# Attention heads in pairs of 64 stack rows, with the row maximum written into the query stack by DMA

## What was changed

A head now has 64 stack rows: eight groups of eight instead of six. Two heads share the 128 partitions, and their matmuls are issued alternately on partitions 0 to 63 and 64 to 127, into different PSUM banks. Of the two new rows a head uses one partition each: ones on the key side, and on the query side the high and low part of the negative maximum, which ScalarE's queue writes for each step with two DMAs from `mt_sb`; the other partitions of those rows are zeroed by DMA. The `m_rows` matmuls and the memsets of the whole stack go away, the copy of the turned maximum moves from VectorE to ScalarE, and the order of TensorE's and ScalarE's work within a step is different. The diff, cut to its core:

```diff
-TERMS = 6
+TERMS = 8
+ROWS = TERMS * HD
 Q_TERMS = (0, 0, 0, 1, 1, 2)
 K_TERMS = (0, 1, 2, 0, 1, 0)
+FIRST_MAX = len(Q_TERMS)
+PIECES = 2 * len(Q_TERMS) + TERMS - FIRST_MAX
...
+        ones_dram = nc.dram_tensor("ones_rows", [P, P], BF16)
+        zeros_dram = nc.dram_tensor("zero_rows", [P, D], F32)
...
-        stack = big[:, :].bitcast(BF16).rearrange("p (c w h t) -> p c w h t", c=2, w=2, h=H)
+        stack = big[:, 0:8192].bitcast(BF16).rearrange("p (c w h t) -> p c w h t", c=2, w=2, h=H // 2)
...
-        m_rows = sb("m_rows", [P, H, P], BF16)
...
+        def zero_rows(n):
+            return bass.AP(zeros_dram.bitcast(BF16), 0, [[0, n], [0, H // 2], [1, CT]])
...
-                    sp.wait_ge(stacked[p], 192 * (n // 2))
+                    sp.wait_ge(stacked[p], 16 * PIECES * (n // 2))
                 for w in range(2):
                     sp.wait_ge(parts_made[p], 2 * (n // 2) + w + 1)
                     sp.dma_start(parts_dram[p][w].ap().rearrange("n d t -> d n t"), qkp[:, p, w, :, :]).then_inc(
                         parts_stored[p][w], 16)
+                if n == 0:
+                    sp.wait_ge(consts_stored, 16 * 2)
+                if n == NCH:
+                    sp.wait_ge(w1_copied, NB * SECTIONS)
                 if n in (0, 1, NCH, NCH + 1):
-                    sp.wait_ge((zeroed_0, zeroed_1)[p], 1 if n < NCH else 3)
+                    for r in range(FIRST_MAX, TERMS):
+                        sp.dma_start(stack[r:P:TERMS, p, 1, :, :], zero_rows(TERMS * 2)).then_inc(holes_cleared[p], 16)
+                    sp.wait_ge(holes_cleared[p], 16 * 2 * (1 + n // NCH))
+                    for b in range(2):
+                        r0 = ROWS * b + FIRST_MAX
+                        sp.dma_start(stack[r0:r0 + 2, p, 1, :, :], ones_dram.ap()[0:64, :]).then_inc(ones_placed[p], 16)
                 if n >= 2:
 
                     sp.wait_ge(st_ready, 2 * CB * (n - 1))
+                for r in range(FIRST_MAX, TERMS):
+                    sp.dma_start(stack[r:P:TERMS, p, 0, :, :], zero_rows(TERMS * 2)).then_inc(stacked[p], 16)
...
-                            pe.matmul(heads(dst), anti_b[:, :], bias_sb[:, 0, n, m0:m0 + 4, :], start=(n == 0),
+                            pe.matmul(heads(dst), anti_b[:, :], bias_sb[:, 0, n, 8 * half + b:8 * half + 8:2, :], start=(n == 0),
                                       stop=False, skip_group_check=True)
                     else:
                         row = causal_b[:, :] if s == 1 else mask_neg[:, g % NSEQ, :]
                         pe.matmul(heads(dst), ident_b[:, :], over(row, 4), start=True, stop=False,
                                   skip_group_check=True)
-                    for k in range(4):
-                        h = 8 * half + 4 * b + k
-                        mm = pe.matmul(dst[:, P * k:P * k + P], stack[:, p, 0, h, P * j:P * j + P],
-                                       stack[:, p, 1, h, P * j:P * j + P], start=False, stop=(k == 3),
+                for k in range(4):
+                    for b in range(2):
+                        r0, i = ROWS * b, 4 * half + k
+                        c0 = 512 * b + P * k
+                        mm = pe.matmul(bank[0][:, c0:c0 + P], stack[r0:r0 + ROWS, p, 0, i, P * j:P * j + P],
+                                       stack[r0:r0 + ROWS, p, 1, i, P * j:P * j + P], start=False, stop=(k == 3),
                                        skip_group_check=True)
                 mm.then_inc(s_ready, 1)
...
-                    m0 = 8 * half + 4 * b
                     if s == 0:
                         for n in range(3):
-                            pe.matmul(heads(dst), anti_b[:, :], bias_sb[:, 1, n, m0:m0 + 4, :], start=(n == 0),
+                            pe.matmul(heads(dst), anti_b[:, :], bias_sb[:, 1, n, 8 * half + b:8 * half + 8:2, :], start=(n == 0),
                                       stop=False, skip_group_check=True)
                     else:
 
                         row = causal_b[:, :] if s == 1 else mask_neg[:, g % NSEQ, :]
                         pe.matmul(heads(dst), row, over(ident_b[:, :], 4), start=True, stop=False,
                                   skip_group_check=True)
-                    for k in range(4):
-                        h = m0 + k
-                        pe.matmul(dst[:, P * k:P * k + P], stack[:, p, 1, h, P * j:P * j + P],
-                                  stack[:, p, 0, h, P * j:P * j + P], start=False, stop=False,
-                                  skip_group_check=True)
-                        mm = pe.matmul(dst[:, P * k:P * k + P], m_rows[:, h, :], mt_sb[:, g % 2, :], start=False,
-                                       stop=(k == 3), skip_group_check=True)
+                for k in range(4):
+                    for b in range(2):
+                        r0, i = ROWS * b, 4 * half + k
+                        c0 = 512 * b + P * k
+                        mm = pe.matmul(bank[1][:, c0:c0 + P], stack[r0:r0 + ROWS, p, 1, i, P * j:P * j + P],
+                                       stack[r0:r0 + ROWS, p, 0, i, P * j:P * j + P], start=False, stop=(k == 3),
+                                       skip_group_check=True)
                 mm.then_inc(st_ready, 1)
...
-                        pe.wait_ge(stacked[n % 2], 192 * (n // 2) + 192)
+                        pe.wait_ge(stacked[n % 2], 16 * PIECES * (n // 2 + 1))
...
-                    pe.wait_ge(mt_free, t)
-                    scores_t(t - 1, 0)
...
+                if g0 <= t - 2 < g1:
+
+                    g = t - 2
+                    p, j = g // CB % 2, g % CB
+                    pe.wait_ge(exp_done, 2 * g + 2)
+                    if g:
+                        pe.wait_ge(o_copied, g)
+                    pe.wait_ge(build_free, nbuild(g // CB, "v") + 1)
+                    for h in range(H):
+                        r, q = 32 * (h % 4), h // 4
+                        mm = pe.matmul(pb(4)[r:r + 32, P * q:P * q + P], vpad[:, p, j, h, :],
+                                       probs[g % 2][:, P * h:P * h + P], start=True, stop=True,
+                                       skip_group_check=True)
+                    mm.then_inc(av_done, 1)
                 if t < g1:
                     scores(t, 1)
                 if g0 <= t - 1 < g1:
-                    scores_t(t - 1, 1)
+                    if t - 1 in (0, CB, NSEQ, NSEQ + CB):
+                        pe.wait_ge(ones_placed[(t - 1) // CB % 2], 16 * 2 * (1 + (t - 1) // NSEQ))
+                    pe.wait_ge(m_placed, 32 * t)
+                    scores_t(t - 1, 0)
...
-                if g0 <= t - 2 < g1:
-
-                    g = t - 2
-                    p, j = g // CB % 2, g % CB
-                    pe.wait_ge(exp_done, 2 * g + 2)
...
+                if g0 <= t - 1 < g1:
+                    scores_t(t - 1, 1)
...
-                act.activation(probs[g % 2][:, 1024 * half:1024 * half + 1024], bank[1][:, :], ACT.Exp,
-                               scale=score_scale[:, s:s + 1]).then_inc(exp_done, 1)
+                act.activation(
+                    probs[g % 2][:, 1024 * half:1024 * half + 1024].rearrange("p (k b q) -> p b k q", b=2, q=P),
+                    bank[1][:, :].rearrange("p (b k q) -> p b k q", b=2, q=P), ACT.Exp, scale=score_scale[:, s:s + 1]).then_inc(exp_done, 1)
...
-                if g0 <= t - 1 < g1:
-                    exp_of(t - 1, 0)
...
-                    exp_of(t - 1, 1)
-                build_at(last, t, 1, lambda *b: build_act(act, *b))
                 if g0 <= t - 2 < g1:
                     g = t - 2
                     act.wait_ge(av_done, g + 1)
                     if g >= 2:
                         act.wait_ge(ot_ready, g - 1)
                     act.copy(osb[g % 2][:, :], pb(4)).then_inc(o_copied, 1)
+                if g0 <= t - 1 < g1:
+                    exp_of(t - 1, 0)
+                build_at(last, t, 1, lambda *b: build_act(act, *b))
+                if t < g1:
+                    act.wait_ge(mt_ready, t + 1)
+                    if t >= 2:
+                        act.wait_ge(m_placed, 32 * (t - 1))
+                    act.copy(mt_sb[0:2 * H, t % 2, :], pb(7).bitcast(BF16)[0:2 * H, 0:P]).then_inc(mt_free, 1)
+                    act.wait_ge(mt_free, t + 1)
+                    for b in range(2):
+                        r0 = ROWS * b + FIRST_MAX
+                        act.dma_start(stack[r0:r0 + 2, t // CB % 2, 0, :, P * (t % CB):P * (t % CB) + P],
+                                      mt_sb[H * b:H * b + H, t % 2, :]).then_inc(m_placed, 16)
+                if g0 <= t - 1 < g1:
+                    exp_of(t - 1, 1)
...
-                dve.tensor_reduce(nmax[:, 8 * half:8 * half + 8], heads(bank[0][:, :]), AX.X, ALU.max,
+                dve.tensor_reduce(nmax[:, 8 * half:8 * half + 8].rearrange("p (k b) -> p b k", b=2),
+                                  bank[0][:, :].rearrange("p (b k q) -> p b k q", b=2, q=P), AX.X, ALU.max,
...
```

(57 more changed lines are left out.)

## The program it belongs to

```python
energy = jnp.einsum('bhqd,bhkd->bhqk', q, k)     # stage 0: + bias; stage 1: causal; stage 2: mask
att = jax.nn.softmax(energy * scale, axis=-1)    # exp(x - max) / sum
out = jnp.einsum('bhqk,bhkd->bhqd', att, v)
x = _layernorm(x + out @ Wo)
```

## Where the time went without the edit

| what | value |
|---|---|
| time, median of 3 runs | 1113.5 us (1111.39 to 1115.6) |
| the profiled execution: its own time, its span | 1113.04 us, 1111.3 us |
| TensorE busy | 914.1 us, 82% of the span |
| ScalarE, VectorE, GpSimd busy | 530.0, 487.1, 299.7 us |
| chain that ended last | PE 53%, POOL 11%, DVE 10%, DMA 9%, ACT 7% |
| one maximum of eight heads (L616) | 1223 ns, x96 |
| one exponential of eight heads (L557) | 1113 ns, x96 |
| mean clock granted to TensorE | 0.943 of full speed |

### Its profile

How to read it: one execution, slowest core, us unless ns; L and a number is a source line. 1 busy time by engine, 2 the same in 40 slices (tenths; PEclk the granted TensorE clock), 3 DMA queues, 4 the chain that set the end, 5 groups by cost and what they waited for, 6 DMA issues and landing times.

```text
span 1111.3 us, 24690 instructions
## 1 busy us (share of the span) xinstructions
PE 914.1 (82%) x8826; PEld 741.5 (67%) x8826; DVE 487.1 (44%) x1331; ACT 530.0 (48%) x959; POOL 299.7 (27%) x347
## 2 busy tenths in 40 slices
PE   3399999686089989889889999946899999998892
PEld 2166666444089888889888989934677767775452
DVE  4345555344313232223323232334666666674475
ACT  1433334232147666566656666742444434354552
POOL 7011210214402222222222323441422213311123
PEclk9999999897589999999999999977999999999996
DMA  5633030049022222222222223252222333200000
GB/s 151 155 97 91 21 91 2 1 123 325 18 77 85 75 75 75 76 75 82 68 83 68 87 72 87 79 135 76 65 70 82 96 97 94 75 16 2 1 10 29
DMA packets 106119, 85.78 MB, mean 77 GB/s; under 512 B 10513, under 2 KB 96273, under 8 KB 106001
## 3 DMA queue, kind: packets, MB, share of 16 engines
q1 hardware_dynamic: 101584, 74.71, 23.5%
q0 software_dynamic: 4416, 9.45, 2.8%
HBM read 53.28 MB, written 29.80 MB: 75 GB/s over the span
## 4 chain that ended last, share of the span: by engine, by line
PE 53%; POOL 11%; DVE 10%; DMA 9%; ACT 7%; issue 7%; SPq 1%; ACTq 0%; POOLq 0%; DVEq 0%
PE bank L1358 7%; PE bank L1348 7%; PE bank L542 4%; POOL slots_x L1167 4%; POOL scratch_b L1175 4%; PE bank L467 3%; PE bank L479 3%; PE bank L476 3%; PE bank L452 3%; PE bank L444 3%; DMA rest<-slots_x 2%; PE bank L472 2%; PE bank L1490 2%; PE bank L448 2%; ACT scratch_e L557 2%
## 5 line engine op out<-in xcount | busy, mean ns | idle before, releaser
L1358 PE MATMUL bank<-big,qkp 128*128 x1472 | 199.5, 279 | 6.8 <-ACT qkp L1380 5.9
L1348 PE MATMUL bank<-qkp 128*128 128x128 f32 x1472 | 200.6, 280 | 4.9 <-ACT qkp L1374 3.4
L557 ACT ACTIVATE scratch_e<-bank,score_scale 128x1024 f32<-128x1024 f32 x96 | 106.9, 1113 | 192.9 <-PE bank L479 192.9
L1348 PEld LDWEIGHTS bank<-qkp 128*128 128x128 f32 x1472 | 183.3, 196 | 8.7 <-ACT qkp L1374 5.0
L1358 PEld LDWEIGHTS bank<-big,qkp 128*128 128x128 f32 x1472 | 182.1, 195 | 9.7 <-issue 9.6
L616 DVE TENSOR_REDUCE nmax<-bank 128x8 f32<-128x1024 f32 x96 | 117.4, 1223 | 120.1 <-PE bank L452 119.7
L1397 DVE COPY qkp<-bank 128x128 f32<-128x128 f32 x184 | 53.3, 291 | 252.8 <-PE bank L1339 216.2
L1374 ACT COPY qkp<-big 128x512 f32 x184 | 113.7, 618 | 88.5 <-issue 56.0
L1380 ACT ACTIVATE qkp<-bank 128x512 f32<-128x512 f32 x184 | 109.0, 592 | 47.2 <-PE bank L1348 39.2
L601 POOL TENSOR_TENSOR lnv<-lnv,neg_half 128x4 f32<-128x4 f32 (+1 forms) x22 | 24.3, 1103 | 364.8 <-DVE lnv L594 364.8
L1167 POOL DMA_INDIRECT slots_x<-scratch_b,small x64 | 61.9, 967 | 173.0 <-DVE small L1300 155.7
(11 more groups left out here) (245 smaller groups left out, 1381.2 us busy)
## 6 DMA issues: line engine op xcount, KB each, us to landing
rest<-slots_x SPq DMA_DIRECT2D x40, 256.0 KB, 2.7
big<-parts_q SPq DMA_DIRECT2D x72, 128.0 KB
big<-parts_k SPq DMA_DIRECT2D x72, 128.0 KB
slots_y<-scratch_b SPq DMA_DIRECT2D x20, 256.0 KB
slots_y<-chunks SPq DMA_DIRECT2D x20, 256.0 KB
parts_q<-qkp SPq DMA_DIRECT2D x12, 384.0 KB, 2.5
parts_k<-qkp SPq DMA_DIRECT2D x12, 384.0 KB, 2.6
big<-in_L_ffn_W SPq DMA_DIRECT2D x1, 4096.0 KB, 20.1
```

What stands on the lines that cost most here:

```text
L557: act.activation(probs[g % 2][:, 1024 * half:1024 * half + 1024], bank[1][:, :], ACT.Exp, scale=score_scale[:, s:s + 1]).then_inc(exp_done, 1)
L1348: mm = pe.matmul(pb(2 + j % 2)[:, P * c:P * c + P], w1_block[j % 2][:, P * c:P * c + P], xsT_sb[j % 2], start=True, stop=True, skip_group_ ...
L1358: mm = pe.matmul(pb(6 + j % 2)[:, 0:D], hT_sb[j % 2][:, P * c:P * c + P], w2_sb[:, bass.ds(e + P * c, D)], start=(c == 0), stop=(c == FC - 1))
```

## Expected

Attention steps were taken as bound by TensorE. From 1113.5 us, 67 (48 steps at 1.4) and 5 for the start gave about 1042; a few microseconds for DMAs meeting restacks made it 1046 us, range 1010 to 1092.

## Timing with the edit

Faster: a run takes 1.5% less time than it did.

| | before | after |
|---|---|---|
| time, median of 4 runs each | 1112.6 us (1111.39 to 1115.6) | 1096.14 us (1094.42 to 1096.77) |
| ratio after / before, 95% interval | | 0.9846 (0.9822 to 0.987) |
| the profiled execution: time, span | 1113.04 us, 1111.3 us | 1096.77 us, 1095.0 us |
| TensorE busy | 914.1 us | 876.4 us |
| mean granted clock | 0.943 | 0.939 |

What follows compares the result with a forecast made beforehand.

Steps and rivals of the forecast that it cites:

- the gain of an attention step: In each of 48 attention steps: about 1.4 us less time, 67 us in all.
- just enough: Maximum's DMA ahead of scores_t: the order leaves it about three microseconds to land, taken to be just enough.
- the 1.8 forecast: TensorE's work per attention step: falls by 1.8 us, 0.9 from removed matmuls and 0.9 from halves running side by side.
- m_rows, the 16 matmuls of a step that added the maximum: TensorE, attention steps: removing one small matmul for each of 16 heads saves about 0.9 us a step.
- Pairs: The 32 remaining score matmuls use half the rows each, alternating; if two run side by side, another 0.9 us a step go.
- near 1080 us: Case of halves running one after the other: TensorE's work falls by only 0.9 us a step, time near 1080 us.
- The allowance for waits: Each half waits for its reader (maximum 1.22 us, exponential 1.11), so TensorE idles more; 1.4 of 1.8 us a step kept.
- The start: Kernel start: GpSimd's 6.92 us memset and m_rows building leave the chain, extra stack DMAs come in; 5 us gained.
- The slow landing: Small DMAs queue behind stack transfers, 6 us to land: step about 8.5 us, time about 1160; slower by over 0.5%: 0.08.

## Review

### Why the prediction was wrong

The forecast was 1046 us (range 1010 to 1092), the measured time 1096.14 us. The direction was right; the gain of an attention step was mis-sized, 1.4 us forecast, on average 0.25 us measured in stages 1 and 2 (the last 32 steps) and 0.5 in stage 0 (the first 16). A plain step, one without builds or stack transfers beside it, gained nothing: 6.99 us before, 7.07 after.

**The main cause** of so small a gain is two steps of the forecast that failed: the issue of the maximum's DMAs had no price in it, and the pairs of half-row matmuls, counted at 0.9 us a step, saved nothing. First the DMAs: the change put the issue of two DMAs, 1.28 us, on ScalarE ahead of the second exponential, on which the products with v and then the next step's scores wait. TensorE's work in stages 1 and 2 fell by 25.7 us, and 17.7 us of it came back as idle time. With one DMA instead of two the kernel took 0.9671 of the time before instead of 0.9846, about 19 us less, as much as with neither of the two, the maximum left out (0.9668); with a third small DMA behind the two, 0.41 us of issue, a plain step grew by 0.44 us. The prediction had only thought of whether the data lands in time, "just enough"; the price of issuing on an engine that also computes stood at nothing in its sum. This accounts for about 20 of the 50 us by which the forecast was off. The other 30 us are missing even without the two DMAs: there TensorE's work in stages 1 and 2 fell by 29.4 us, 0.9 a step, half of the 1.8 forecast. That is the second step that failed, the pairs, below. The Trainium skill, "DMA: Bandwidth & Descriptors", section "Issuing engines are not separate DMA queues", calls the sequencer time to initiate a DMA "usually small relative to the DMA itself". The trace does not contradict that (the third DMA, to DRAM, took 0.41 us to issue and a median of 2.5 us from issue to landing), but here 0.62 us of issue for each of the two decided the plain step, because the exponential stood behind it.

**m_rows, the 16 matmuls of a step that added the maximum (forecast 0.9 us a step): right in kind.** Deleting only them from the kernel before gave a ratio of 0.9739, 28 us, 0.6 us a step of the 0.9 in TensorE's work: it did bound the kernel. In stages 1 and 2 of the profile about half of the work taken away showed in the time, 11.4 of 24.4 us.

**Pairs (forecast another 0.9 us): wrong.** The eight half-row matmuls of a group do overlap, two starting within 0.003 us, four slots of about 0.057 us instead of eight. But each group stands between full-row matmuls, and about 0.1 us is lost at either change, a price that the forecast did not have: in a half of scores, two wide ones take 0.44 us, the first half-row one starts 0.53 us after the first of them, and the next full-row load comes 0.33 us later, about 0.87 us in all against 0.88 before. The Trainium skill, "TensorEngine Tiling (Array Packing)", section "Key Properties", says that changing the tiling mode drains TensorE; the trace agrees, with these 0.1 us. So with the change TensorE's work in stages 1 and 2 fell by 0.8 us a step instead of the 1.8 forecast, no more than with the m_rows matmuls left out of the kernel before (25.7 and 24.4 us over 32 steps). With the pairs in the old order of the work, and neither m_rows matmuls nor DMAs, the kernel stood at 0.9806, no better than 0.9739 without m_rows alone. The prediction had named near 1080 us as the time if the two halves run one after the other. Without its DMAs the kernel does stand there (0.9668 of 1112.6 us is 1076), but not for that reason: the halves do run side by side.

**The allowance for waits (0.4 us a step): enough without the DMAs, too small with them.** With the change TensorE's idle time in stages 1 and 2 rose by 17.7 us, 0.55 us a step; without any DMA it rose by 1.4 us in all. A plain step still took 6.2 to 6.5 us there, 0.5 to 0.8 less than before, because TensorE waits for a maximum of 1.23 us, the split maximum and an exponential of 1.11 us in turn. Without any DMA this order gained about 37 us, not 67. What working pairs would have gained in it is not measured; in the loop that sets a plain step only one half of the scores stands.

**The new order (given no value): worth 1.4%.** The same work without the DMAs takes 0.9806 in the old order and 0.9668 in the new one, at a granted clock in stages 1 and 2 of 0.94 and 0.98; the runs do not separate the two. So the parts are, in ratios: m_rows -2.6%, pairs and stack +0.7%, order with its clock -1.4%, two DMAs +1.8%, together -1.5%.

**The start (forecast 5 us): 2.8 us**, the right mechanism. **The slow landing** named as the strongest way to end slower did not happen: the waits for it add up to 6 to 8 us of TensorE's time in stages 1 and 2, and without any DMA the kernel is no faster than with one.

### What to carry to other kernels

When a matmul is replaced by a small DMA, count the issue on the engine that issues it, and look what that engine has to do right behind it; here joining two DMAs of 0.62 us into one, by placing the rows at an even stride of partitions, gave more time than the whole change had. Before counting on matmuls that share the rows of the array, count how often full-row matmuls come in between. And once the busiest engine loses work, add up the loop of one step through all engines as well: where it is the longer, as in the plain steps here (7.07 us, of which TensorE worked 5.8), it and not the work removed sets the gain.

### What the runs showed of the hardware that was not expected

A DMA of two partitions (4 KB, 16 pieces of 256 bytes) took ScalarE's queue 0.62 us to issue, one of four partitions with twice the data 0.54 us, and one to a contiguous place in DRAM 0.41 us: the number of DMAs counted more than their bytes. The change between full-row and half-row matmuls cost about 0.1 us each way. Half-row matmuls overlapped just as well when four on one half were issued before four on the other (eight weight loads in 0.23 us either way).
